# Three changes to a decoder layer's kernel: where the context's rows are loaded and summed, where the last tile's states are summed, and the order of the scan's units

## The diff under test

The context's rows are loaded behind x tile 11, and ScalarE sums them after x tiles 12, 13 and 14. GpSimd makes the drive of unit 1. The step sizes' second part has bank `y` in place of a gate bank, and gate group 1 waits for the first part alone. The states of the last two units are summed by GpSimd (half of unit 30) and VectorE. The tables are new.

```diff
+KEYS_AT = 11
+KEY_MEANS = {12: 0, 13: 1, 14: 2}
-DT_PE = {0: 1, 4: 2, 8: 3, 13: 4}
+DT_PE = {0: 1, 4: 2, 7: 3, 13: 4}
-SOFT_ACT = {1: 1, 3.5: 2, 8.5: 3, 13.5: 4}
+SOFT_ACT = {0.5: 1, 3: 2, 8.5: 3, 13.5: 4}
-KMEAN_ACT = {18.5: 0, 21.5: 1, 24: 2}
-BY_POOL = sorted(POOL_DRIVES.values())
+BY_POOL = sorted([1, *POOL_DRIVES.values()])
-INPUT_POOL = {1: 1, 5: 2, 8: 3, 11: 4, 16: 5, 20: 6, 24: 7}
+INPUT_POOL = {2: 1, 5: 2, 6: 3, 12: 4, 16: 5, 19: 6, 23: 7}
...
-        DT_BANK = (M[0], M[0], M[1], M[0], M[1])
+        DT_BANK = (M[0], YB, M[1], M[0], M[1])
@@ sync
+                if n == KEYS_AT:
+                    sp.dma_start(kv[:, :, :], ctx.rearrange("(c p) n -> p c n", p=SC)).then_inc(kv_in, 16)
                 if n == CONTEXT_AT:
-                    sp.dma_start(kv[:, :, :], ctx.rearrange("(c p) n -> p c n", p=SC)).then_inc(kv_in, 16)
@@ gpsimd
             pool_inputs(0)
+            drive(1)
...
+            pool.wait_ge(hc_done, UNITS - 1)
+            before = h[:, (UNITS - 2) % STATES, :, :]
+            pool.tensor_tensor(before[:, 0:RUNS // 2, :], before[:, 0:RUNS // 2, :], before[:, RUNS // 2:RUNS, :],
+                               ALU.add).then_inc(folded, 1)
@@ scalar, behind the convolution of x tile i
+                if i in KEY_MEANS:
+                    context_mean(KEY_MEANS[i])
@@ scalar, behind the units
-            y_rows(GROUPS - 1)
+            act.wait_ge(folded, 1)
+            act.wait_ge(xd_ready, NG)
+            act.copy(h[:, (UNITS - 2) % STATES, RUNS // 2, :], xd[:, NI - 1, :]).then_inc(skip_in, 1)
@@ tensor, gate_tile
-                        pe.wait_ge(dt_ready, g + 1)
+                        pe.wait_ge(dt_ready, g + 1 if g > 1 else 1)
@@ tensor, behind the units
-            sum_states(UNITS - 2)
-            sum_states(UNITS - 1)
-            out_tile(NI - 2, [0])
-            y_back(GROUPS - 1)
-            out_tile(NI - 2, [1])
-            out_tile(NI - 1, [0])
+            out_tile(NI - 2)
+            out_tile(NI - 1)
             rows_turn(1, rows, x1_ready, 0)
-            out_tile(NI - 1, [1])
+            rows_turn(1, rows, x1_ready, 1)
@@ vector, behind the units
             gated(GROUPS - 2)
-            gated(GROUPS - 1)
+            dve.wait_ge(last_hc, 1)
+            dve.reduce_sum(LAST_SUM, h[:, (UNITS - 1) % STATES, :, :].rearrange("p r t -> p t r"), AX.X).then_inc(added, 1)
+            dve.wait_ge(skip_in, 1)
+            dve.reduce_sum(b1[:, 0, :], h[:, (UNITS - 2) % STATES, 0:RUNS // 2 + 1, :].rearrange("p r t -> p t r"), AX.X).then_inc(added, 1)
+            dve.wait_ge(added, 2)
+            dve.tensor_tensor(LAST_SUM, LAST_SUM, b1[:, 0, :], ALU.add).then_inc(added, 1)
+            dve.wait_ge(added, 3)
+            dve.wait_ge(sg_ready, NG)
+            dve.tensor_tensor(v[:, NI - 1, :], LAST_SUM, sg[:, NI - 1, :], ALU.mult).then_inc(v_ready, 1)
```

More of the change, by code:

```diff
@@ L71 @@
 GATE_TILES = {0: [4], 4: [5], 5: [6, 7], 6: [8, 9], 9: [10, 11], 11: [12], 13: [13], 14: [14], 15: [15]}
-DT_PE = {0: 1, 4: 2, 8: 3, 13: 4}
-OUT_TILES = {17: [0, 1], 18: [2], 20: [3], 21: [4], 23: [5, 6], 24: [7, 8], 26: [9], 27: [10], 29: [11], 30: [12]}
-BACK_PE = {5.5: 0, 10: 1, 14: 2, 17.5: 3, 21.5: 4, 25.5: 5, 30: 6}
-LATE_SUMS = [3, 6, 7, 8, 10, 14, 15, 16, 18, 19, 22, 23, 26, 27, 28, 29, 30, 31]
-SOFT_ACT = {1: 1, 3.5: 2, 8.5: 3, 13.5: 4}
[L77 to L81, removed]
-BY_POOL = sorted(POOL_DRIVES.values())
-KMEAN_ACT = {18.5: 0, 21.5: 1, 24: 2}
-STEP_DVE = {2: 1, 6.5: 2, 12: 3, 16: 4}
+DT_PE = {0: 1, 4: 2, 7: 3, 13: 4}
+OUT_TILES = {17: [0, 1], 18: [2], 19: [3], 21: [4], 23: [5, 6, 7], 25: [8], 26: [9], 28: [10, 11], 31: [12]}
+BACK_PE = {6: 0, 9.5: 1, 13: 2, 17.5: 3, 22.5: 4, 25.5: 5, 30: 6}
+LATE_SUMS = [3, 6, 7, 8, 10, 12, 14, 15, 16, 18, 19, 22, 23, 26, 28, 29, 30, 31]
+SOFT_ACT = {0.5: 1, 3: 2, 8.5: 3, 13.5: 4}
+LOG_ACT = {1: 1, 5: 2, 9.5: 3, 14.5: 4}
+GATE_ACT = {1.5: 0, 7: 1, 11.5: 2, 16: 3}
+ROWS_ACT = {5: 0, 10: 1, 13.5: 2, 17.5: 3, 21: 4, 25.5: 5, 29.5: 6}
+POOL_DRIVES = {0: 3, 4: 7, 8: 11, 12: 15, 15: 19, 20: 23, 23: 27, 28: 31}
+BY_POOL = sorted([1, *POOL_DRIVES.values()])
+STEP_DVE = {2: 1, 6: 2, 12: 3, 16.5: 4}
 INPUT_DVE = {3: 1}
-INPUT_POOL = {1: 1, 5: 2, 8: 3, 11: 4, 16: 5, 20: 6, 24: 7}
-INPUT_ACT = {6.5: 2, 9.5: 3, 13.5: 4, 17.5: 5, 21: 6, 26: 7}
-GATE_DVE = {3: 0, 8.5: 1, 13: 2, 17.5: 3}
-GATED_DVE = {7: 0, 11.5: 1, 15.5: 2, 19: 3, 22: 4, 27: 5, 30.5: 6}
+INPUT_POOL = {2: 1, 5: 2, 6: 3, 12: 4, 16: 5, 19: 6, 23: 7}
+INPUT_ACT = {6.5: 2, 9.5: 3, 13.5: 4, 17.5: 5, 21.5: 6, 26: 7}
+GATE_DVE = {3: 0, 8: 1, 13: 2, 17.5: 3}
+GATED_DVE = {7: 0, 11.5: 1, 15: 2, 19: 3, 22: 4, 27: 5, 30.5: 6}
 CONST = {"conv_w": (0, NI * KC), "conv_b": (NI * KC, NI), "a_log": (NI * (KC + 1), NI * NS),
@@ L172, in decoder_layer @@
         u = U[:, 0:W].rearrange("p (j t) -> p j t", j=GT)
-        Y = [YB[0:L, 0:ST * P]] * (SUBS - 1) + [YB[0:L, 0:P], DA[0][0:L, 0:P]]
-        YT = [YB[:, ST * P:ST * (P + L)]] * (SUBS - 1) + [YB[:, ST * P:ST * P + L], DA[0][:, P:P + L]]
+        Y = [YB[0:L, 0:ST * P]] * (SUBS - 1) + [YB[0:L, 0:P]]
+        YT = [YB[:, ST * P:ST * (P + L)]] * (SUBS - 1) + [YB[:, ST * P:ST * P + L]]
+        LAST_SUM = YB[:, 0:L]
         OUT = M
@@ L218, in decoder_layer @@
         last_hc, l_ready, esum_ready = sem("last_hc"), sem("l_ready"), sem("esum_ready")
+        folded, skip_in, added = sem("folded"), sem("skip_in"), sem("added")
         mix_full, res_ready, stored = (sem(n) for n in ("mix_full", "res_ready", "stored"))
@@ L350, in drive @@
                 at = q // UPS
-                if q < UPS:
+                if q == 1:
+                    pool.wait_ge(b1_copied, 1)
+                elif q < UPS:
                     pool.wait_ge(bc_in[q - 1], 16)
                 pool.wait_ge(pool_input, at + 1)
-                pool.wait_ge(scan_done, q - DRIVES + 1)
+                if q >= DRIVES:
+                    pool.wait_ge(scan_done, q - DRIVES + 1)
+                b_n = b1[:, :, :].unsqueeze(2).to_broadcast([P, NU, ST, L]) if q == 1 else by_state(q, 0)
                 pool.tensor_tensor(shaped(q, drv[:, q % DRIVES, :, :]), by_tile(q, u_pool[:, at % 2, :, :]),
-                                   by_state(q, 0), ALU.mult).then_inc(pool_drive, 1)
+                                   b_n, ALU.mult).then_inc(pool_drive, 1)
+            pool.wait_ge(u_ready, 1)
             pool_inputs(0)
+            drive(1)
             for q in range(UNITS - 1):
@@ L404, in silu, with context_mean @@
                 act.activation(xs[:, i, :], xs[:, i, :], ACT.Silu).then_inc(x_silu, 1)
+            def context_mean(c):
+                if c == 0:
+                    act.wait_ge(kv_in, 16)
+                else:
+                    act.wait_ge(kmean_ready, c)
+                act.activation(soft[0:SC, :, :].rearrange("p s t -> p (s t)")[:, 0:H], kv[:, c, :], ACT.Identity,
+                               scale=-1.0 / H, accum_out=kmean[:, c:c + 1]).then_inc(kmean_ready, 1)
             for i in range(NI):
@@ L421, in soft_abs @@
                 act.wait_ge(z_full, p + 1)
+                if p == 0:
+                    act.wait_ge(kmean_ready, 3)
                 act.activation(soft[:, 0, 0:dt_columns(p)], DT_BANK[p][:, 0:dt_columns(p)], ACT.Abs).then_inc(z_abs, 1)
@@ L476, in drive_inputs @@
                 act.copy(u[:, j:j + ST, :], u_pool[:, s % 2, :, :]).then_inc(u_ready, 1)
[L478 to L485, removed]
             def beside(q):
@@ L501, in beside @@
                     drive_inputs(INPUT_ACT[q])
-                if q in KMEAN_ACT:
-                    context_mean(KMEAN_ACT[q])
             soft_abs(0)
@@ L588, in dt_tiles @@
                 if p == 1:
-                    pe.wait_ge(dt_ready, 1)
+                    pe.wait_ge(bc_copied, 2)
                 if p >= 2:
@@ L600, in broadcast @@
                     row = R + 2 * (first + n) + s
-                    last = pe.matmul(o[:, n * L:(n + 1) * L], lhsT=ident[R:SSM, row:row + 1].to_broadcast([2 * NS, P]),
-                                     rhs=bc[R:SSM, :], start=True, stop=True)
+                    last = pe.matmul(o[:, n * L:(n + 1) * L], lhsT=ident[0:SSM, row:row + 1].to_broadcast([SSM, P]),
+                                     rhs=bc[:, :], start=True, stop=True)
                 return last
@@ L610, in sum_states @@
                 if q == 0:
-                    pe.wait_ge(bc_copied, 2)
+                    pe.wait_ge(dt_ready, 2)
                 if first:
-                    if 0 < g < GROUPS - 1:
+                    if g:
                         pe.wait_ge(v_ready, g)
@@ L616, in sum_states @@
                     pe.wait_ge(xd_ready, tile // GT + 1)
-                    if g == GROUPS - 1:
-                        pe.wait_ge(hc_done, q + 1)
                     for i, t in enumerate(tiles):
                         turn(Y[g][:, i * P:(i + 1) * P], xd[:, t, :], start=(i == 0), stop=False)
-                if q < UNITS - 1:
-                    pe.wait_ge(hc_done, q + 1)
```

(22 more changed lines are left out.)

## What the kernel has to compute

```
x, gate = layernorm(x) @ W_in.T                  # 2048 channels each
x = silu(conv4(x)); ts, B, C = rms(x @ W_x.T)    # 16 states
dt = softplus(ts @ W_dt.T + b_dt)
state = state * exp(dt * A) + dt * x * B         # scan along 112 rows, for 2048 x 16
y = sum over the 16 states (state * C) + x * D
x1 = x + (y * silu(gate)) @ W_out.T
x2 = x1 + softmax(layernorm(x1) @ ctx.T) @ ctx   # ctx: 375 x 1024
out = x2 + routed part(layernorm(x2))
```

## Where the time went without the edit

| | us |
|---|---|
| median of 3 runs | 180.33 (179.49 to 182.4) |
| the profiled execution | 182.06, span 180.0 |
| the three sums of the context's rows on ScalarE (L484) | 1045 ns each, 190 ns more to read the sum |

### Its profile

One profiled execution on the slowest core, in us unless ns is written; L12 is line 12 of the kernel. 1 busy time (PEld: TensorE's weight loads), 2 busy tenths in 40 slices (PEclk: granted clock), 3 DMA queues, 4 the chain that ended last, 5 costly groups with the idle time before them and its releaser, 6 DMA issues.

```text
span 180.0 us, 3115 instructions; the slowest of 8 cores (173.7 to 180.0 us)
## 1 busy us (share of the span) xinstructions
PE 160.8 (89%) x1102; PEld 133.8 (74%) x1102; DVE 130.0 (72%) x180; ACT 115.2 (64%) x367; POOL 98.4 (55%) x67
## 2 busy tenths in 40 slices
PE   6679999999995699999798988998989799899982
PEld 6669999999995699989688874755647466356771
DVE  0333464644297997999999999999999993335663
ACT  2043533244499938999999999999999750122140
POOL 1000022022014599978989969999799999900000
PEclk9988999999999669999999999999999999999998
DMA  4999999998008999999999895874000000000003
GB/s 91 269 321 321 340 333 338 294 245 329 24 2 257 286 336 411 327 276 209 197 222 213 245 347 213 298 261 179 0 23 21 0 4 0 0 0 0 0 4 102
DMA packets 9691, 33.03 MB, mean 183 GB/s; under 512 B 1444, under 2 KB 1924, under 8 KB 9483
## 3 DMA queue, kind: packets, MB, share of 16 engines
q1 hardware_dynamic: 9292, 32.50, 59.0%
q10 hardware_dynamic: 384, 0.33, 0.9%
HBM read 32.36 MB, written 0.47 MB: 182 GB/s over the span
## 4 chain that ended last, share of the span: by engine, by line
PE 39%; ACT 18%; DVE 13%; POOL 12%; DMA 10%; issue 6%; SPq 0%; DVEq 0%; POOLq 0%; ACTq 0%
PE decay L565 17%; ACT decay L460 13%; POOL h L368 8%; DVE h L867 6%; PE shared L644 5%; DMA rows<-x 4%; DMA bc_all<-bc_rows 4%; POOL drv L355 3%; PE y L548 3%; PE shared L565 3%; PE decay L731 3%; DVE drv L855 3%; DMA bc_rows<-bc 2%; PE decay L548 2%; PE y L576 2%
## 5 line engine op out<-in xcount | busy, mean ns | idle before, releaser
L460 ACT ACTIVATE decay<-dt,a_neg 128x111 f32<-128x111 f32 x256 | 73.0, 340 | 1.0 <-DVE h L867 0.9
L368 POOL TENSOR_TENSOR h<-h,bc_all 128x896 f32<-128x896 f32 x31 | 64.2, 2090 | 6.5 <-DVE h L867 6.3
L867 DVE TENSOR_TENSOR_SCAN h<-decay,drv 128x896 f32<-128x896 f32 x31 | 62.1, 2012 | 1.9 <-ACT decay L460 1.7
L565 PE MATMUL shared<-xnT,wr 128*128 128x112 f32 x256 | 32.9, 285 | 3.8 <-DVE dt L820 3.8
L565 PEld LDWEIGHTS shared<-xnT,wr 128*128 128x128 f32 x256 | 31.3, 200 | 4.4 <-DVE dt L820 4.2
L644 PE MATMUL shared<-wr,v 128*112 128x512 f32 x64 | 29.9, 595 | 2.0 <-DVE sg L831 1.3
L548 PE MATMUL y<-ident,h 128*112 128x128 f32 x240 | 30.8, 280 | 0.0
L548 PEld LDWEIGHTS y<-ident,h 128*112 128x112 f32 x240 | 27.9, 138 | 3.6 <-issue 2.5
L565 PE MATMUL decay<-xnT,wr 128*128 128x112 f32 x256 | 30.4, 284 | 0.0
L565 PEld LDWEIGHTS decay<-xnT,wr 128*128 128x128 f32 x256 | 30.3, 201 | 0.0
L796 DVE SCALAR_TENSOR_TENSOR xs<-decay,cst,xs 128x111 f32<-128x111 f32 (+2 forms) x48 | 15.9, 331 | 14.9 <-ACT xs L408 13.7
(11 more groups left out here) (131 smaller groups left out, 141.1 us busy)
## 6 DMA issues: line engine op xcount, KB each, us to landing
wr<-w_in SPq DMA_DIRECT2D x32, 512.0 KB, 13.5
wr<-w_out SPq DMA_DIRECT2D x16, 512.0 KB, 15.4
kv<-ctx SPq DMA_DIRECT2D x1, 1500.0 KB
kT<-ctx_t SPq DMA_DIRECT2D x1, 1500.0 KB, 32.7
bc_all<-bc_rows SPq DMA_DIRECT2D x3, 448.0 KB, 6.4
wx<-w_x SPq DMA_DIRECT2D x1, 768.0 KB, 15.9
wdt<-w_dt SPq DMA_DIRECT2D x1, 520.0 KB
rows<-x SPq DMA_DIRECT2D x2, 224.0 KB, 6.4
```

The costliest lines, as they stand in the source:

```text
L368: pool.tensor_tensor(hc, hc, by_state(q, 1), ALU.mult).then_inc(hc_done, 1)
L460: ins = act.activation(decay[q % DECAYS][:, r, 1:L], dt[:, tile, 1:L], ACT.Exp, scale=a_neg[:, tile, n:n + 1])
L565: last = pe.matmul(o, lhsT=w[:, k * P:(k + 1) * P], rhs=xnT[:, k, :], start=(k == 0), stop=(k == NK - 1))
L867: dve.tensor_tensor_scan(states, D[q % DECAYS][:, 0:RUNS * L], drv[:, q % DRIVES, :, :].rearrange("p r t -> p (r t)"), 0.0, ALU.mult, ALU. ...
```

## Timing with the edit

Run time went up by 11.0%.

The changed kernel takes 200.2 us (median of 4 runs, 199.55 to 202.02) against 180.23 for the kernel before: a ratio of 1.1104, with a 95% interval of 1.105 to 1.1158. It is 20 us slower.

The account below looks back on a forecast made before the run. VectorE was taken to set the pace in the units. Gains of 1.7 us there and 1.7 us behind the last scan, less 0.2 us charged for the load, gave -3.2 us: 177.1 us, between 174.5 and 179.4.

Parts of the forecast that it names:

- The cost of loading the context's rows early: X stage: 0.6 MB of the 1500 KB fits the slices, the rest takes 2.7 us of a gap; charged 0.2 us.
- 1.7 us in the units from taking away ScalarE's wait for the third part of the step sizes: Units: ScalarE freed by some 7 us, of which 1.7 us of VectorE's 2.3 us idle time comes back.
- 1.7 us behind the last scan, from summing the last states on VectorE: Tail: 1.3 us from an earlier gating of tile 15, some 0.4 us from the output projection's second half.
- the sums: Behind the last scan, on VectorE: 896 elements in 1.07 us, taken like a drive, and 560 in 0.67 us.
- the output projection's second half: Tail: no longer behind the turning of the first half, it gives some 0.4 us more.
- The way to slower that was named: Store of B and C pushed back 4.6 us, no gain in the units, only the tail's 1.7 us remain: 183.2 us.

## Review

### Why the prediction failed

The main cause of the 20 us is the one line that loads the context's 1500 KB behind x tile 11. With that line alone the kernel took 200.76 us; with all of the change but this load and its sums it took 181.18, a ratio of 1.0001 to the kernel before. TensorE waited 16.4 to 19.6 us, by core, for x tile 12, the first load behind the context's rows in the queue.

**The cost of loading the context's rows early ("The rows' 1500 KB go into the x stage ... I charge 0.2 us"): wrong by 20 us.** The step counted bytes at the rate of all 16 DMA engines, 340 GB/s, found 0.6 MB of slack before 45 us and room for the rest behind it. Three things were missed, and the time of the x stage (TensorE's products for the 16 x tiles, median of the cores), 28.6 us before and 49.2 after, can be followed through them.

- *The load runs on 5 engines.* It writes 125 partitions. With the load cut into partitions 0 to 119 and 120 to 124 the x stage took 36.4 us (on the four cores whose clock was not lowered); cut at 115 it took 49.8, about as uncut. In the changed kernel the DMA engines are busy for 0.31 from 52 to 60 us, which is five of 16. The Trainium skill, DMA: Bandwidth & Descriptors, section "Why a DMA increments its semaphore by 16 and not by 1", says that a transfer uses the largest number of engines up to 16 that divides its slowest dimension; by that 125 gives 5, 115 gives 5, 120 gives 15 and the 128 of an x tile 16, and the runs agree: a share of 0.31 and 0.32 was left with 125 and 115, and 120 relieved the wait. By the rule on that page the fullest engine's share of the load, an estimate, is 300 KB uncut and 108 KB with the cut at 120; at the 300 and 325 ns that 4 KB took there, these would be some 22 and 9 us. x tile 12 landed at 49.8 us, though TensorE was ready for it at 30.35. From 36.4 to 49.2, the five engines cost some 13 us of the x stage.
- *While the load passes, all 16 engines slow down.* The DMA engines moved 223 GB/s from 27.5 to 47 us, fully busy, against 336 before; 4 KB took some 300 ns against 159. With the rows loaded as three transfers of 128 partitions it was 333 to 347 GB/s and 159 ns, and the x stage took 30.4 us. That is some 6 us more of the x stage, of which a little goes to the fullest engine's bytes (96 KB when spread evenly). The kernel before shows the same in two places (core 1; the last three numbers are TensorE's granted clock, the DMA engines' busy share and GB/s):

```profile
34.00:38.00 4.00, 4.00 (x38) 4.00 (x37) 2.29 (x7) 1.25 (x4) 0.93 (x1) 1.00 1.01 209
78.00:96.00 18.00, 15.25 (x130) 14.13 (x129) 18.00 (x15) 17.84 (x57) 15.39 (x10) 1.00 1.02 216
```

In the second, the context's rows pass in the units, and 4 KB take some 305 to 316 ns; in the changed kernel, which has no such load there, they take 159. In the first, `wdt` passes, 65 partitions of one 8 KB row each, and 4 KB of the tiles beside it take some 290 to 360 ns. So the slowness came with two loads of other than 128 partitions, from two sources and with one row or three to a partition. The even load differs from the uncut one in both, 128 partitions and one row to a partition in each transfer; no run changed one of them alone, and that the partitions are what counts is argued from `wdt`. The prediction's 340 GB/s was not the rate at which this load had been moved in the kernel before. What the engines get in each other's way at was not measured. The Trainium skill, same page, section "The descriptor swizzle", says that in a 128-partition transfer each engine writes one memory port; that would fit, but no run here shows ports.
- *The bytes themselves are not free.* Evenly spread they still make the x stage 1.8 us longer and the stretch from there to the store of B and C 1.6 us (7.8 against 6.2): TensorE waits for x tiles (0.8 to 2.0 us on five of the cores), for `wx` (up to 1.2 us) and for the first gate tile (up to 0.8 us). That kernel took 184.47 us, a ratio of 1.021 to the kernel before. The slack that the prediction found lay in the DMA's slices; what mattered was by how much each tile came ahead of its use.

The granted clock is part of these times: it stood at 0.50, 1.2 GHz, when TensorE took up work behind the long wait, and the last four x tiles took 9.25 us in place of some 7.2.

**1.7 us in the units from taking away ScalarE's wait for the third part of the step sizes ("The change takes away that wait ... I take 1.7 us of it"): wrong.** The wait did not go; it was 3.6 us before, 4.6 after, and 5.1 with the load and its sums put back. The prediction named TensorE's wait for the second step sizes as its cause. With this gone TensorE waits for GpSimd, which makes the drive of unit 3 ahead of unit 1's product, and that drive waits for the rows of B and C. The table's shift of that step from 3.5 to 3 then lets it hold up unit 4's decays, and VectorE idles 3.5 us there. This is read from the traces; no run changed that order alone. VectorE's idle time in the units rose from 2.3 to 4.2 us, and the units took 100.5 us against 99.9, no less than before, though the three sums were gone from them.

**1.7 us behind the last scan, from summing the last states on VectorE: the sign was right, 0.7 was measured** (30.8 us from the last scan to the end, against 31.5). The term mis-sized is the sums: 896 elements took 1.70 us and not 1.07, the price of a drive of as many elements, and 560 took 1.11 and not 0.67. So the last tile's gating starts 0.2 us earlier and not 1.3; the other 0.5 us lie behind it, where 0.4 were forecast for the output projection's second half.

**The way to slower that was named**, the 1500 KB pushing back the store of B and C by their full 4.6 us (183.2 us), named the right line of the change, but the loss came ahead of the store, at x tile 12, and was 20.6 us in place of 4.6.

### What to carry to other kernels

Before a load is moved ahead of others in a queue, look at its partition count and at the rate at which it moves where it stands now: here a load on five engines held up the next load on all 16, and its cost went by the fullest engine's bytes, not by the total over the mean rate. Read DMA slack tile by tile (landing against first use), since busy shares and GB/s of a slice do not tell it. And a step moved earlier in an engine's list is only a gain if what it waits for is also earlier.

### What the runs showed of the hardware that was not expected

- While 1500 KB for 125 partitions passed, all 16 DMA engines were busy at 223 GB/s in place of 336, and 4 KB took some 300 ns in place of 159. As 128 partitions, three times 512 KB: 333 to 347 GB/s and 159 ns. A load of 65 partitions by 8 KB in the kernel before: 209 GB/s.
- A sum over eight runs of 112 on VectorE, read at a stride of 112 elements, took 1.70 us for 896 elements; the product of as many took 1.09.
